# A transformer layer with experts on eight cores: another order of attention units and loads, scores in float32r

### What is the reference?

```python
x = x + attention(layernorm(x))   # 16 heads of 32, softmax in key blocks of 128, then w_out and b_out
x = x + cross(layernorm(x))       # logits: einsum('bln,bmn->blm', ln, softmax(query @ key.T)), query and key from ctx_1024
x = x + experts(layernorm(x))     # 8 experts, 512 -> 512 -> 512, silu(gate) * up
# attention, for a block j of keys:
s = einsum('bhnqd,bhkd->bhnqk', qb, k_j) * scale
m_ij = max(s); p = exp(s - m_ij); l_ij = sum(p)
l_new = alpha * l + beta * l_ij
out_new = alpha * l / l_new * out + beta * l_ij / l_new * einsum('bhnqk,bhkd->bhnqd', p, v_j)
# experts: gate = x @ Wg (+ x @ Ga @ Gb for the first two), up and down likewise; router weights per token
out = einsum('bte,ebtd->btd', weights, out_of_experts)
```

### Which lines change?

The units run in the order of `UNITS`: (tile 0, group 0), (tile 1, group 0), then the other groups of tile 0, then those of tile 1. Keys and queries are kept as high and low float32r parts, and a unit's scores are three float32r products per head, issued product by product over the four heads. The two sums of tile 0 have no product with the identity: ScalarE copies the product out of PSUM, GpSimd adds it to `xall`, and the statistics read `xall`. The loads have another order, with the context ahead of tokens 2 and 3; the lists of all engines are reordered to match. The last two steps of the down products run tile by tile.

```diff
+UNITS = ((0, 0), (1, 0), (0, 1), (0, 2), (0, 3), (1, 1), (1, 2), (1, 3))
...
-        kT = over("kT", 72, [P, NG, S])
+        kT_hi, kT_lo = over("kT_hi", 72, [P, NG, S], F32R), over("kT_lo", 48, [P, NG, S], F32R)
+        qT_lo = over("qT_lo", 56, [P, NG, OWN], F32R)
...
             load_tokens(0)
             load_tokens(1)
             load_identity()
-            load_queries(0)
+            load_context_weight(1)
+            load_context()
+            load_context_weight(0)
+            load_temperature()
             load_tokens(2)
             load_tokens(3)
+            load_queries(0)
+            load_context_bias(0)
             load_keys(0)
-            load_context_weight(0)
-            load_context_weight(1)
-            load_context()
-            load_context_bias(0)
+            load_router()
+            load_queries(1)
+            load_keys(1)
             load_context_bias(1)
-            load_keys(1)
-            load_queries(1)
             load_values()
...
+            def first_sum():
+                pool.wait_ge(y_out_made, 1)
+                pool.tensor_tensor(xall[:, 0, :], xall[:, 0, :], part_sum, ALU.add).then_inc(x1_made[0], 1)
+
+            def second_sum():
+                pool.wait_ge(c_out_made, 1)
+                pool.tensor_tensor(xall[:, 0, :], xall[:, 0, :], part_sum, ALU.add).then_inc(x2_made[0], 1)
...
             def keys_out(g, src):
                 act.wait_ge(k_psum, g + 1)
-                act.activation(kT[:, g, :], bank[src], ACT.Copy).then_inc(kT_made, 1)
+                act.activation(kT_hi[:, g, :], bank[src], ACT.Copy).then_inc(kT_made, 1)
...
+            def first_attention_out(src):
+                act.wait_ge(y_psum, 1)
+                act.wait_ge(bias_added, QB)
+                act.activation(part_sum, bank[src], ACT.Copy).then_inc(y_out_made, 1)
...
+            def keys_low(g, src):
+                dve.wait_ge(kT_made, g + 1)
+                dve.tensor_tensor(kT_lo[:, g, :], bank[src], kT_hi[:, g, :].bitcast(F32), ALU.subtract).then_inc(kT_lo_made, 1)
+
+            def queries_low(g, src):
+                dve.wait_ge(qT_made, g + 1)
+                dve.scalar_tensor_tensor(out=qT_lo[:, g, :], in0=bank[src][:, 0:OWN], scalar=ATT_SCALE, in1=qT_hi[:, g, :].bitcast(F32),
+                                         op0=ALU.mult, op1=ALU.subtract).then_inc(qT_lo_made, 1)
...
-                t, g = divmod(n, NG)
+                t, g = UNITS[n]
                 pe.wait_ge(kT_made, g + 1)
                 pe.wait_ge(qT_made, g + 1)
-                for i in range(HG):
-                    rows = slice(i * HD, (i + 1) * HD)
+                mine = slice(t * P, (t + 1) * P)
+                heads = [slice(i * HD, (i + 1) * HD) for i in range(HG)]
+                for i, rows in enumerate(heads):
                     if n:
                         pe.wait_ge(exp_made, HG * (n - 1) + i + 1)
-                    pe.matmul(bank[i], qT[rows, g, t * P:(t + 1) * P], kT[rows, g, :], start=True, stop=True).then_inc(s_psum, 1)
+                    pe.matmul(bank[i], qT_hi[rows, g, mine], kT_hi[rows, g, :], start=True, stop=False)
+                pe.wait_ge(qT_lo_made, g + 1)
+                for i, rows in enumerate(heads):
+                    pe.matmul(bank[i], qT_lo[rows, g, mine], kT_hi[rows, g, :], start=False, stop=False)
+                pe.wait_ge(kT_lo_made, g + 1)
+                for i, rows in enumerate(heads):
+                    pe.matmul(bank[i], qT_hi[rows, g, mine], kT_lo[rows, g, :], start=False, stop=True).then_inc(s_psum, 1)
...
-                last = pe.matmul(bank[dst], OT[:, g, j * P:(j + 1) * P], w_o[:, g, :], start=False, stop=g == NG - 1)
+                last = pe.matmul(bank[dst], OT[:, g, j * P:(j + 1) * P], w_o[:, g, :], start=j == 0 and g == 0, stop=g == NG - 1)
...
             turn_row(0)
             turn_row(1)
+            context(0, 6)
+            context(1, 7)
             turn_row(2)
             turn_row(3)
             queries_high(0, 5)
             queries_low(0, 5)
-            context(0, 6)
-            context(1, 7)
+            keys(0, 4, first)
+            keys(0, 4, second)
             pe.wait_ge(cqk_made, 1)
             keys(1, 6, first)
-            keys(0, 4, first)
-            keys(0, 4, second)
             keys(1, 6, second)
             scores(0)
...
-            for s in range(FIRST, NS + DLAG):
-                if s < NS:
-                    for m in range(2):
-                        tokens_high(s, m)
-                        tokens_low(s, m)
+            for s in range(FIRST, NS):
+                for m in range(2):
+                    tokens_high(s, m)
+                    tokens_low(s, m)
                 for j in range(QB):
                     down_tile(s - DLAG, j)
+            for j in range(QB):
+                for s in range(NS - DLAG, NS):
+                    down_tile(s, j)
```

More of the change, by code:

```diff
@@ L166, in build @@
             sem(n) for n in ("bias_added", "wr_hi_made", "wr_lo_made", "temp_made", "index_set"))
[L167 removed]
+        k_psum, kT_made, q_psum, qT_made, v_psum, v_made, kT_lo_made, qT_lo_made = (
+            sem(n) for n in ("k_psum", "kT_made", "q_psum", "qT_made", "v_psum", "v_made", "kT_lo_made", "qT_lo_made"))
         cqk_psum, cqk_made, e_psum, e_max_made, e_exp_made, e_rec_made, att_made, aT_psum, aT_made = (
@@ L174, in build @@
         fix_psum, fixed = sem("fix_psum"), sem("fixed")
-        y_psum, x1_made, c_psum, x2_made = sem("y_psum"), sem("x1_made"), sem("c_psum"), sem("x2_made")
+        y_psum, c_psum, y_out_made, c_out_made = sem("y_psum"), sem("c_psum"), sem("y_out_made"), sem("c_out_made")
+        x1_made, x2_made = [sem(f"x1_made{j}") for j in range(QB)], [sem(f"x2_made{j}") for j in range(QB)]
         own_stats_made, own_var_made, own_rstd_made, xn_ready = (
@@ L340, in _ @@
             weigh(1, 2)
+            queries_weight_low(3)
+            keys_weight_low(3)
             weigh(1, 3)
-            keys_weight_low(3)
-            queries_weight_low(3)
+            add_bias(0)
             weigh(2, 0)
@@ L353, in _ @@
             weigh(4, 1)
-            add_bias(1)
             weigh(4, 2)
             weigh(4, 3)
-            unit_low(0, 1)
+            add_bias(1)
+            unit_low(0, 0)
+            unit_low(1, 0)
             weigh(5, 0)
@@ L558, in _ @@
-            keys_first(0, 3)
-            att_exp(0, 6)
-            att_exp(1, 7)
+            keys_weight_high(3)
             exponentials(2, 0)
             exponentials(2, 1)
-            heads_out(0)
+            queries_weight_high(3)
+            keys_first(0, 3)
             exponentials(2, 2)
             exponentials(2, 3)
+            heads_out(0)
+            gains(2)
+            att_exp(0, 6)
             keys_first(1, 0)
             keys_first(1, 1)
-            keys_out(3, 6)
@@ L569, in _ @@
-            gains(2)
-            queries_out(3, 7)
             keys_first(1, 2)
             keys_first(1, 3)
+            att_exp(1, 7)
+            exponentials(3, 0)
+            exponentials(3, 1)
+            heads_out(1)
+            exponentials(3, 2)
+            exponentials(3, 3)
+            keys_first(2, 0)
+            keys_out(3, 6)
+            keys_first(2, 1)
+            queries_out(3, 7)
+            keys_first(2, 2)
+            gains(3)
+            keys_first(2, 3)
             att_out(0, 6)
@@ L574, in _ @@
             att_out(1, 7)
[L575 to L579, removed]
+            exponentials(4, 0)
+            exponentials(4, 1)
+            exponentials(4, 2)
             att_exp(2, 6)
             att_exp(3, 7)
-            exponentials(3, 2)
-            exponentials(3, 3)
+            heads_out(2)
+            exponentials(4, 3)
+            gains(4)
             att_out(2, 6)
-            gains(3)
+            keys_first(3, 0)
@@ L609, in _ @@
             keys_first(4, 3)
-            unit_high(0, 0)
+            unit_high(1, 0)
+            heads_out(4)
+            unit_high(0, 1)
             gains(5)
@@ L660, in _ @@
             gate_out(1)
+            gate_out(2)
+            gate_out(3)
+            unit_high(3, 0)
             mid_high(0)
             mid_high(1)
[L663 to L667, removed]
             mid_high(2)
             mid_high(3)
+            unit_high(3, 1)
             unit_high(4, 0)
@@ L797, in first_stats @@
             def first_stats(j, src):
-                dve.wait_ge(y_psum, j + 1)
-                own_stats(2 * j, j, src)
+                if j == 0:
+                    dve.wait_ge(x1_made[0], 1)
+                else:
+                    dve.wait_ge(y_psum, j + 1)
+                own_stats(2 * j, j, bank[src] if j else xall[:, 0, :])
             def first_norm(j):
-                dve.wait_ge(x1_made, j + 1)
+                dve.wait_ge(x1_made[j], 1)
                 own_norm(2 * j, j)
             def second_stats(j, src):
-                dve.wait_ge(c_psum, j + 1)
-                own_stats(2 * j + 1, j, src)
```

(194 more changed lines are left out.)

216 lines of the change are left out of this document (89 added, 127 removed).

### Where does the old version spend its time?

How to read it: one execution, slowest core, us unless ns; L and a number is a source line. 1 busy time by engine, 2 the same in 40 slices (tenths; PEclk the granted TensorE clock), 3 DMA queues, 4 the chain that set the end, 5 groups by cost and what they waited for, 6 DMA issues and landing times.

```text
span 268.4 us, 4667 instructions; the slowest of 8 cores (264.5 to 268.4 us)
## 1 busy us (share of the span) xinstructions
PE 249.7 (93%) x1750; PEld 201.8 (75%) x1750; DVE 154.3 (57%) x282; ACT 138.1 (51%) x260; POOL 128.3 (48%) x89
## 2 busy tenths in 40 slices
PE   0679999999898999997999999999999999999994
PEld 0547787675654556554899999999999999999993
DVE  3722884788899886375456237663436434354342
ACT  3545660776767786452472344665544645454310
POOL 0023397250566597951325619765647465564000
PEclk9999999999799999999999999999999999999999
DMA  5799998000005034224042425776754467540002
GB/s 140 223 242 240 215 331 268 2 0 0 2 7 153 0 83 154 81 83 153 4 156 79 158 60 187 230 236 232 234 191 149 138 233 233 163 151 3 2 0 78
DMA packets 28326, 35.51 MB, mean 132 GB/s; under 512 B 2448, under 2 KB 19472, under 8 KB 28304
## 3 DMA queue, kind: packets, MB, share of 16 engines
q1 hardware_dynamic: 28304, 35.22, 42.9%
HBM read 34.69 MB, written 0.52 MB: 131 GB/s over the span
## 4 chain that ended last, share of the span: by engine, by line
PE 82%; DVE 6%; DMA 3%; ACT 3%; SPq 3%; issue 1%; POOL 0%; DVEq 0%; ACTq 0%
PE banks L1240 12%; PE banks L1250 11%; PE banks L1241 11%; PE banks L57 7%; PE banks L58 7%; PE banks L59 7%; PE banks L1135 4%; PE banks L1146 4%; DMA w_k<-wk 3%; PE banks L1171 3%; PE banks L1185 3%; PE banks L1157 3%; DVE row_max L739 2%; PE banks L1076 2%; PE banks L1080 1%; PE banks L1203 1%
## 5 line engine op out<-in xcount | busy, mean ns | idle before, releaser
L324 POOL TENSOR_TENSOR wlo<-raw,whi 128x1024 fp32r<-128x1024 f32 x34 | 82.8, 2440 | 61.9 <-ACT whi L485 61.6
L1240 PE MATMUL banks<-own_both,whi 128*128 128x256 f32 x256 | 64.0, 283 | 0.7 <-issue 0.7
L1241 PE MATMUL banks<-own_both,wlo 128*128 128x256 f32 x256 | 63.9, 283 | 0.0
L485 ACT ACTIVATE whi<-raw 128x1024 fp32r<-128x1024 f32 x48 | 50.3, 1052 | 1.1 <-DMA raw<-Wg 1.0
L1240 PEld LDWEIGHTS banks<-own_both,whi 128*128 128x128 f32 x256 | 48.8, 191 | 2.5 <-issue 0.9
L1241 PEld LDWEIGHTS banks<-own_both,wlo 128*128 128x128 f32 x256 | 49.0, 191 | 1.1
L317 POOL TENSOR_TENSOR e_tiles<-e_tiles,coef 128x512 f32<-128x512 f32 x32 | 32.7, 1047 | 33.9 <-DVE coef L766 33.9
L1250 PE MATMUL banks<-own_both,whi 128*128 128x256 f32 x256 | 40.3, 283 | 0.0
L911 DVE TENSOR_TENSOR banks<-banks,e_tiles 128x256 f32<-128x256 f32 x32 | 13.8, 431 | 39.7 <-PE banks L1250 38.7
L1250 PEld LDWEIGHTS banks<-own_both,whi 128*128 128x128 f32 x256 | 35.0, 192 | 0.0
L507 ACT ACTIVATE e_tiles<-banks 128x256 f32<-128x256 f32 x32 | 12.1, 382 | 37.2 <-PE banks L1250 37.1
(11 more groups left out here) (148 smaller groups left out, 361.3 us busy)
## 6 DMA issues: line engine op xcount, KB each, us to landing
raw<-Wg SPq DMA_DIRECT2D x16, 512.0 KB, 4.9
raw<-Wu SPq DMA_DIRECT2D x16, 512.0 KB, 6.0
raw<-Wd SPq DMA_DIRECT2D x16, 512.0 KB, 3.9
xall<-x SPq DMA_DIRECT2D x4, 256.0 KB, 4.6
w_q<-wq SPq DMA_DIRECT2D x4, 256.0 KB, 10.7
w_k<-wk SPq DMA_DIRECT2D x4, 256.0 KB, 10.6
w_v<-wvT SPq DMA_DIRECT2D x1, 1024.0 KB, 12.2
w_o<-w_outT SPq DMA_DIRECT2D x1, 1024.0 KB, 10.9
```

Of the source, the lines that this page charges most:

```text
L324: pool.tensor_tensor(unit_part(wlo[u % 3], m), raw_part(u, m), unit_part(whi[u % 3], m).bitcast(F32), ALU.subtract)\
L485: act.activation(unit_part(whi[u % 3], m), raw_part(u, m), ACT.Copy).then_inc(hi_made[m], 1)
L1240: pe.matmul(bank[2 * m + s % 2][:, 0:OWN], hi[:, k, :], own_hi[:, k, :], start=k == 0, stop=False)
L1241: pe.matmul(bank[2 * m + s % 2][:, 0:OWN], lo[:, k, :], own_hi[:, k, :], start=False, stop=False)
```

### What were the times without the change?

| what | before |
|---|---|
| median of 3 runs | 269.34 us |
| the profiled execution | 270.16 us, span 268.4 us |
| spans of the cores | 264.5 to 268.4 us |
| mean granted TensorE clock | 0.994 to 1.000 |
| TensorE (PE) busy | 249.7 us, 93% |
| VectorE (DVE) busy | 154.3 us, 57% |
| ScalarE (ACT) busy | 138.1 us, 51% |
| GpSimd (POOL) busy | 128.3 us, 48% |
| chain that ended last | PE 82%, DVE 6%, DMA 3%, ACT 3% |

### Faster or slower?

The edit saved 1.5% of the run time.

The changed kernel takes 266.07 us at the median of 5 runs, the kernel before 269.68 us beside it: a ratio of 0.985, 95% interval 0.981 to 0.990, or about 4.0 us. On another chip it was 265.78 against 269.81 us: 0.983 (0.976 to 0.989). Both are clear of no gain; neither puts the gain clearly over 2%. These ratios, unlike the medians (3.6 us apart), use fast runs alone, as a kernel on eight cores has a slower state in some executions, at a lower granted clock, and on the chip of the first four experiments every run of the kernel before was in it.

A forecast was written before the change was run, and what follows sets the result against it. TensorE, busy 93% of the span, was taken to bound the kernel. Gains of 2.5 + 1.8 + 1.5 + 0.5 less 0.5 made 5.8 us off 269.34, giving 263.5 us, range 259.5 to 268.0.

The forecast's parts named there:

- Scores, 2.5 us forecast: Attention scores: three rounds of four overlapping float32r products take some 0.75 us a unit instead of 1.07; 2.5 us gained.
- the feared 277 us: Attention scores: float32r products on 32 rows do not overlap, 2.8 us a unit, 13.5 us more; slower had chance 0.11.
- Identity products, 1.8 us forecast: Sums of tile 0: two identity products on TensorE fall away at 0.86 to 1.06 us each; 1.8 us gained.
- The front, 1.5 us forecast: Before the first scores: context products run in TensorE's wait for tokens, first group's keys go first; 1.5 us gained.
- The end, 0.5 us forecast: Kernel end: the first of two accumulations, 1.43 us together, can run under the second tile's products; 0.5 us gained.
- VectorE's loss, 0.5 us forecast: Softmax stage: eight low parts, some 4.5 us, load busy VectorE, and tile 0's sums take longer; 0.5 us lost.

The follow-up runs named there:

- the first four experiments: Changed kernel with f32 scores, identity-product sums, or the old front: 275.78, 278.43, 275.62 us; kernel before with float32r scores alone: 281.58 us.

### Why was the prediction right, and which terms of it were wrong?

The forecast was 263.5 us, the sum of four gains and one loss. Measured were 266.07 us, a ratio of 0.985 (0.981 to 0.990), some 4.0 us less. Direction and range held; a gain of over 2%, which had the larger chance (0.50), did not come. That the sum lies near is partly luck: its largest terms were wrong in opposite directions, and one large term was missing.

**The main cause** is the attention stretch, from the first scores to the first expert product: 97.5 us where the kernel before had 99.5 us, on cores at full clock. It is the sum of three effects, each measured at full clock. The new order of units and calls alone lengthens the stretch by 3.6 us, to 103.1 us, as TensorE's idle time in it rises from 5.45 to 9.35 us. Taking the sums of tile 0 off TensorE then wins 4.5 us. Scores in float32r win 1.1 us. In the old lists the same two parts lost: scores in float32r alone made attention 3.9 us longer (from its second unit on), and the sums of tile 0 through ScalarE and GpSimd alone 0.5 to 1.4 us longer (1.003 of the whole time, 1.000 to 1.005). So the gain needs the parts together. It does not need all of them: in the new order the sums alone already bring the stretch 0.9 us under that of the kernel before (103.1 - 4.5 = 98.6 us, worked out from these). Beside attention, the front gives 0.9 us and the expert part 0.4 us.

**The order, put at nothing.** The forecast counted products taken off TensorE and no price for the new order. It costs 3.6 us. In it TensorE waits 3.7 us around ScalarE's copies of the sums and the normalised tile behind them; in the changed kernel 1.0 us is left of that.

**The clock, not forecast.** About 1 us of the 4.0 us is the granted clock: three of eight cores of the kernel before ran at a mean of 0.66 to 0.83 of it for 5 to 10 us and set the time, no core of the changed kernel did. In repeated runs the slowest cores are 3.8 us apart, the cores at full clock 2.8 us. It is gone in the kernel with the new order alone too, and still there in the old order with only the sums moved. Why the order of work does that is open.

**Scores, 2.5 us forecast.** It took products on four groups of 32 rows to overlap in float32r as in f32, and rounds of them to follow at 0.23 us. The overlap held for all three rounds, the 0.23 us for one step of three; so the feared 277 us did not come. But a unit was to take 0.75 us and holds TensorE 0.90 us, since the first step takes 0.34 us and the step to the next work 0.33 us. 8 x 0.17 = 1.4 us are left, and at the last unit nothing is won: with f32 scores put back into the changed kernel the stretch grows by 1.1 us at full clock.

**Identity products, 1.8 us forecast.** Their own time was right, their effect was not that alone. Put back into the changed kernel they cost 4.5 us: 1.7 us of products and 2.7 us of waits, since the copy that frees the PSUM bank (a part of TensorE's output memory) then waits for the statistics. Taken out of the old lists they gained nothing. What was left out is that a bank's release, and where the other engines' calls stand, decide what a product taken off TensorE is worth. This step was sized 2.7 us too small in the new order.

**The front, 1.5 us forecast.** The first scores start at 23.3 and 23.9 us in two profiles of the changed kernel and at 24.3 us before; with the old front put back it was 24.6 against 23.8 us. So 0.4 to 1 us. The idle place taken for the context was real, but on the slowest core its products took 6.55 us in it and not 3.6 us, and the later tokens' transposes follow right behind them. On three cores the second group's keys then waited another 1.1 to 1.4 us, not for their weights to land but for ScalarE, whose list has the copies of the context first, and these waited for a bias that landed at 18.9 us.

**The end, 0.5 us forecast.** It took both last accumulations of VectorE to be waits in a row on the chain; they were not, and the gain is not there. Rows of the accumulations of before (start us in the line: the first at 264.4, the second at 265.1) and then of the changed kernel:

```profile
L904 DVE SCALAR_TENSOR_TENSOR xall<-banks,wts,xall x2: 750/751/752, 264.4 to 265.1; 128x512 f32<-128x512 f32 x2
```

```profile
260.37 0.75 DVE L944 SCALAR_TENSOR_TENSOR xall<-banks,wts,xall 128x512 f32<-128x512 f32 x1 [1.37 <-PE banks L60]
...
261.30 0.39 PE L60 MATMUL banks<-whi,mid 128*128 128x512 f32 x1
...
261.72 0.75 DVE L944 SCALAR_TENSOR_TENSOR xall<-banks,wts,xall 128x512 f32<-128x512 f32 x1 [0.61 <-PE banks L60]
```

The last product ended at 265.02 us before: the first accumulation already lay under it, and the second began 0.1 us after it. In the changed kernel the second begins 0.03 us after the last product (261.69 us). The chain of before had merged both accumulations into one line of 1.43 us, and I read it as two waits in a row. From the last product to the end it is 3.4 us before and 3.3 us after. The 0.4 us that the expert part did gain come from the new order and not from its last products: with the order alone, and the last products as before, it is 141.6 us too.

**VectorE's loss, 0.5 us forecast.** It was to come from eight more instructions on VectorE, some 4.5 us, and from the longer way of the sums. VectorE is busy 5.3 us more in the stretch (81.01 against 75.73 us), and TensorE idle 1.4 us more; but the low parts are hidden in the new lists, and the waits come from the order.

### What carries over to other kernels?

When TensorE and VectorE are both near full, a cut on one engine pays only where the lists of the others have room for what it adds: cuts and order have to be tried together, since each alone may lose (here 3.9 us, 0.5 to 1.4 us and 3.6 us of the attention stretch) and all together win (2.0 us). Where the metric is the slowest core, compare undisturbed cores too: about 1 us of this gain was the clock. Cost a product moved off TensorE with the release of its PSUM bank: whatever the copy waits for stands in front of the bank's next user. And before a line "x2" of the chain is taken as a delay, look up its members' own starts.

### What did the runs show of the hardware?

Early products ran at half pace though the profile's row gives a granted clock of 1.00 there:

```profile
10.00:20.00 10.00, 10.00 (x37) 6.01 (x36) 5.77 (x11) 4.14 (x10) 0.00 (x0) 1.00 0.89 230
```

The eight context instructions took 6.55 us at 9.43 us, when TensorE had worked 1.94 us so far and been idle for 1.74 us, and 3.60 us at 14.47 us in the kernel before, behind other products. Their weight loads follow each other 0.85 us apart in the first and 0.43 us in the second, the ratio of the levels 1.2 and 2.4 GHz; a single one took up to 1,223 ns against 592 ns. All eight cores of the changed kernel showed it, for three to seven of the eight instructions. By the Trainium skill, "TensorE: Matmul & The Clock Gate", section "What's actually happening", an idle array runs at 1.2 GHz and activity releases it; the pace in this trace agrees, the clock column does not show it. The idle place at the start of this kernel was thus worth about half of what it looked.

A lower granted clock for a few us (a mean of 0.66 over 5 us, of 0.83 over 10 us) hit single cores of the kernel before and not a whole die. The attention stretch of two of them was 1.5 and 1.0 us longer than the 99.5 us of the others, and the third started its scores 2.5 us after the median core.

Float32r products on four groups of 32 rows overlap fully: in the middle of a unit four of 512 columns take the 0.23 us of one full product. In f32 four took 1.07 us and one 0.86 us.

A VectorE instruction with 32 elements in each partition took 2.34 us while GpSimd subtracted weights:

```profile
103.86 7.17 POOL L337 TENSOR_TENSOR wlo<-raw,whi 128x1024 fp32r<-128x1024 f32 x3
```

```profile
102.90 1.29 DVE L829 TENSOR_SCALAR xall<-xall,moments,rstd 128x512 f32<-128x512 f32 x1 [0.54 <-ACT rstd L409]
104.11 2.34 DVE L860 TENSOR_TENSOR wr_lo<-wr_raw,wr_hi 128x32 fp32r<-128x32 f32 x1
```

The first of the two takes 0.55 us where GpSimd rests (at 91.61 and at 112.79 us). The Trainium skill, "SBUF — State Buffer", section "Who interferes with whom", says that a VectorE instruction with two SBUF inputs contends with a GpSimd instruction that reads SBUF, and that the shared ports are an exclusive lock. The 2.34 us, nearly one GpSimd instruction (2.4 us), agree.

The same kernel took 269.8 us on one chip, where its cores had mean granted clocks of 0.98 to 1.00, and 278.1 us on another, where they had 0.93 to 0.98. Whether the chip or the hour made the difference is not shown.
